# Unrolling the query, key, value stage, with its first rows handed in and the scan's first chunk loaded by it

**Profile.** How to read it: one execution, slowest core, us unless ns; L and a number is a source line. 1 busy time by engine, 2 the same in 40 slices (tenths; PEclk the granted TensorE clock), 3 DMA queues, 4 the chain that set the end, 5 groups by cost and what they waited for, 6 DMA issues and landing times. The chain is left out here.

```text
span 2311.8 us, 45080 instructions
## 1 busy us (share of the span) xinstructions
PE 2015.0 (87%) x15568; PEld 1338.3 (58%) x15568; DVE 1634.2 (71%) x3677; ACT 1182.4 (51%) x2232; POOL 796.4 (34%) x645
## 2 busy tenths in 40 slices
PE   6989998889996884889899899744899999889998
PEld 3646665556564553667777677533565665555655
DVE  6786676667874773788888888723567676666885
ACT  3543235553322674888888888721342334654322
POOL 3435750007641442233222332211231763003661
PEclk9999999999998996999999999967899999999999
DMA  4551118982214444111111110042020114994120
GB/s 173 197 181 59 57 41 185 213 189 58 62 37 160 164 155 156 35 45 41 41 43 47 46 41 24 13 143 104 19 65 27 40 50 92 215 213 125 54 65 25
DMA packets 249554, 213.82 MB, mean 92 GB/s; under 512 B 154252, under 2 KB 213204, under 8 KB 249392
## 3 DMA queue, kind: packets, MB, share of 16 engines
q1 hardware_dynamic: 226352, 173.82, 27.2%
q0 software_dynamic: 18432, 21.07, 3.2%
q10 hardware_dynamic: 4608, 16.78, 1.8%
HBM read 93.99 MB, written 113.34 MB: 90 GB/s over the span
## 5 line engine op out<-in xcount | busy, mean ns | idle before, releaser
L825 PE MATMUL ffn_gu<-ffn_x_hi,w_cut 128*128 128x512 bf16 x1920 | 615.2, 382 | 5.6 <-ACT ffn_sg L647 3.1
L647 ACT ACTIVATE ffn_sg<-ffn_gu 128x512 f32<-128x512 f32 x240 | 143.0, 596 | 538.6 <-PE ffn_gu L825 538.5
L1860 ACT ACTIVATE scan_arena<-scan_ps 128x512 bf16<-128x512 f32 (+4 forms) x640 | 329.5, 579 | 77.6 <-PE scan_ps L1930 49.9
L825 PE MATMUL ffn_gu<-ffn_x_lo,w_cut 128*128 128x512 bf16 x960 | 366.8, 382 | 0.0
L563 POOL DMA_INDIRECT ffn_arena<-ys,ffn_r_idx x192 | 205.9, 1072 | 459.6 <-DMA ys<-ffn_slot_temps 368.8
L863 PE MATMUL ffn_out<-w_cut,ffn_h_hi 128*128 128x256 bf16 x1920 | 327.4, 273 | 19.2 <-DVE ffn_h_lo L1164 18.6
L1149 DVE TENSOR_TENSOR ffn_su<-ffn_sg,ffn_gu 128x512 f32<-128x512 f32 x240 | 164.6, 686 | 216.8 <-PE ffn_gu L825 207.6
L825 PEld LDWEIGHTS ffn_gu<-ffn_x_hi,w_cut 128*128 128x128 bf16 x1920 | 190.4, 99 | 211.8 <-issue 11.0
L863 PE MATMUL ffn_out<-w_cut,ffn_h_lo 128*128 128x256 bf16 x960 | 261.6, 272 | 0.0
L1930 PE MATMUL scan_ps<-scan_arena 128*128 128x128 bf16 x2688 | 238.8, 220 | 13.5 <-ACT scan_arena L1860 9.5
L555 POOL DMA_INDIRECT xs<-ffn_arena,ffn_r_idx x192 | 197.8, 1030 | 128.4 <-issue 85.3
(11 more groups left out here) (255 smaller groups left out, 3831.2 us busy)
## 6 DMA issues: line engine op xcount, KB each, us to landing
ys<-ffn_slot_temps SPq DMA_DIRECT2D x128, 256.0 KB, 3.0
xs<-ffn_arena ACTq DMA_DIRECT2D x32, 512.0 KB, 2.8
cols<-qkv_cols SPq DMA_DIRECT2D x8, 1536.0 KB, 5.4
ffn_slot_temps<-ffn_w_dram SPq DMA_DIRECT2D x12, 768.0 KB, 4.6
rows<-qkv_rows SPq DMA_DIRECT2D x8, 1036.0 KB, 8.6
scan_rows<-rows SPq DMA_DIRECT2D x32, 259.0 KB, 2.9
scan_cols<-cols SPq DMA_DIRECT2D x32, 256.0 KB, 2.7
ffn_slot_temps<-down_s_dram SPq DMA_DIRECT2D x16, 384.0 KB, 3.5
```

What stands on the lines that cost most here:

```text
L647: nc.scalar.activation(sg[:, f % 2, :], g_ps[f % 2][:, :], ACT.Silu)\
L825: ins = nc.tensor.matmul(out[:, :], w(v, f, a, kk), xp[:, b.j, kk, :], start=(kk == 0 and n == 0), stop=(kk == KK - 1 and n == 2))
L1860: return nc.scalar.activation(out, in_, ACT.Copy, scale=scale)
```

**Old kernel.**

| | us |
|---|---|
| time, median of 3 runs | 2313.24 (2311.0 to 2313.93) |
| the profiled execution, its own time | 2313.72 |
| span of its trace | 2311.8 |
| last TensorE work of the first experts stage ends | 712.1 |
| qkv stage, first load issued | 717.52 |
| scan, first product | 897.78 |
| rows<-qkv_rows, 8 stores of 1036 KB, issue to landing (median) | 8.6 |
| cols<-qkv_cols, 8 stores of 1536 KB, issue to landing (median) | 5.4 |
| scan_cols<-cols, 32 loads of 256 KB, issue to landing (median) | 2.7 |

**Computes.**

```python
x = x + 0.5 * ffn(layernorm(x))
x = x + attn(layernorm(x))
x = x + 0.5 * ffn(layernorm(x))

def attn(x, ...):
    qkv = silu(x @ W_qkv)
    q = q / (norm(q) + 1e-5); k = k / (norm(k) + 1e-5)
    lr = softplus(x @ W_lr + b_lr + BASE_LR_INV)      # 6 rates per token
    # scan over 8 chunks of 64 tokens per sequence and head
    (w0, w1, w2), out = scan(step, (w0, w1, w2), (q, k, v, lr0, lr1, lr2))
    ...
```

**Patch.**

- The blocks of the qkv stage are unrolled and run in the order 4, 0, 2, 6, 1, 3, 5, 7.
- Block 4 is normalized in the last dense block of the first experts stage, in a tile (`t.xn`) that both stages share; the qkv stage begins with its transposes, and its weights are the first transfer.
- Exp and Ln of the rates are taken once, for all 32 tiles, near the stage's end; the rates stay in SBUF (`fast.rates`), and the scan reads its own from there with a transfer of 24 bytes per row.
- Rows and columns are kept in rings of 6 and 4 tiles and stored tile by tile.
- The first chunk of each scan unit is loaded back during the qkv stage; the scan's own first loads go.
- The norms of the fast weights, before at the stage's end, are spread over three blocks.

```diff
+            def moments_of_handed():
+                mine = x_in[:, HANDED % 2, :, :]
+                dve.wait_ge(y_ready, HANDED + 2)
...
+            def normalize_handed():
+                dve.wait_ge(rstd_ready, NB + NS_ + 1)
...
-                {}]
+                {4: [(moments_of_handed,)], 14: [(normalize_handed,)]} if first else {}]
...
+QKV_ORDER = (4, 0, 2, 6, 1, 3, 5, 7)
...
-            load(0, 0)
             sp.dma_start(w[:, :, :], w_qkv.rearrange("p (k n) -> p k n", k=KK)).then_inc(w_in, 16)
+            load(1)
             sp.dma_start(bias[:, :], b_lr.to_broadcast([P, RATES])).then_inc(w_in, 16)
-            load(1, 1)
+            load(2)
...
+            for g in range(TILES):
+                store(g)
+                i = g // TPB
+                if g % TPB == 1 and i + 3 < NBLK:
+                    sp.wait_ge(xn_ready, i + 2)
+                    load(i + 3)
+                if g % TPB == 3 and 4 <= i < 6:
+                    for n in range(2):
+                        first_chunk((i - 4) * 2 * TPB + n * TPB)
...
-            over_blocks(act, in_turn(products, transposes, prepare, (rate_exps, rate_logs)))
...
+                if g == TILES - 3:
+                    act.wait_ge(rate_args, 1)
+                    nc.scalar.activation(rate_abs[:, :, :], rate_abs[:, :, :], ACT.Exp, scale=-1.0)\
+                        .then_inc(rate_exped, 1)
+                if g == TILES - 2:
+                    act.wait_ge(rate_exped, 1)
+                    nc.scalar.activation(rate_abs[:, :, :], rate_abs[:, :, :], ACT.Ln, bias=1.0)\
+                        .then_inc(rate_lns, 1)
...
+                if 3 <= i < 6:
+                    fast_lengths(i - 3)
+            rates()
...
-                sp.dma_start(rows[:, p, :], rows_in[row]).then_inc(loaded[p], 16)
+                sp.dma_start(rows[:, p, 0:2 * D], rows_in[row]).then_inc(loaded[p], 16)
+                sp.dma_start(rows[:, p, 2 * D:], fast.rates[:, bass.ds(row * RATES, RATES)]).then_inc(loaded[p], 16)
...
-                load_kv(p, p * CHUNKS)
-            for p in range(UNITS):
-                load_q(p, p * CHUNKS)
+                sp.sem_inc(loaded[p], 48)
+                sp.sem_inc(q_loaded[p], 16)
```

More of the change, by code:

```diff
@@ L54 @@
 NS = (3.4375, -4.78125, 2.03125)
[L55 removed]
+SCAN_VECTOR_STEPS = 52
 class Steps:
@@ L89, in __init__ @@
         self.j, self.blocks, self.tiles, self.uses = j, blocks, tiles, uses
[L92 to L120, removed]
 def constants(nc, t, sem, gate_dram):
@@ L610, in _ @@
                 fetch(k)
+                if first and k == RT - 2:
+                    root_of_handed()
                 if k == 0:
@@ L1015, in normalize @@
                 ins.then_inc(xn_ready, 1)
+            def moments_of_handed():
+                mine = x_in[:, HANDED % 2, :, :]
+                dve.wait_ge(y_ready, HANDED + 2)
+                for tt in range(TPB):
+                    own.done(V.bn_stats(stats[:, tt, :], mine[:, tt, :]))
+                own.settle()
+                own.done(V.memset(pad[:, :], 0.0))
+                for tt in range(TPB):
+                    own.done(V.bn_aggr(mean_var[:, tt, :], stats[:, tt, :]))
+                own.settle()
+                V.tensor_scalar(var_eps[:, :], mean_var[:, :, 1], EPS, None, ALU.add).then_inc(var_ready, 1)
+            def normalize_handed():
+                dve.wait_ge(rstd_ready, NB + NS_ + 1)
+                for tt in range(TPB):
+                    own.done(V.tensor_scalar(xn[:, tt, :], x_in[:, HANDED % 2, tt, :], mean_var[:, tt, 0:1],
+                                             rstd[:, tt:tt + 1], ALU.subtract, ALU.mult))
+                own.settle()
             def bcast(ap, n):
@@ L1330, in qkv @@
         rstd = sb("rstd", [P, TPB])
-        xn = sb("xn", [P, TPB, D])
+        xn = t.xn
         xT = sb("xT", [P, KK, BLK])
-        rows = sb("rows", [P, 2, TPB, QKV + RATES])
-        cols = sb("cols", [P, 2, TPB, QKV])
+        rows = sb("rows", [P, R_ROWS, QKV])
+        cols = sb("cols", [P, R_COLS, QKV])
         square = sb("square", [P, 2, 4, P])
@@ L1353, in qkv @@
         x_loaded = [sem(f"x_loaded{j}") for j in range(2)]
-        stored = [sem(f"stored{j}") for j in range(2)]
+        rows_stored = [sem(f"rows_stored{r}") for r in range(R_ROWS)]
+        cols_stored = [sem(f"cols_stored{r}") for r in range(R_COLS)]
         var_ready = sem("var_ready")
@@ L1376, in qkv, with row_of @@
         block = ctx.enter_context(nc.Block())
[L1379 to L1403, removed]
+        def row_of(g):
+            return QKV_ORDER[g // TPB] * TPB + g % TPB
@@ new lines, in in_turn @@
+        def in_turn(products, transposes, prepare):
+            products(0)
+            products(1)
+            for i in range(NBLK):
+                g, more = i * TPB, i + 1 < NBLK
+                products(g + 2)
+                transposes(g)
+                products(g + 3)
+                if more:
+                    prepare(i + 1)
+                transposes(g + 1)
+                if more:
+                    products(g + 4)
+                transposes(g + 2)
+                if more:
+                    products(g + 5)
+                transposes(g + 3)
@@ L1405, in _ @@
         @block.sync
         def _(sp):
[L1407 to L1415, removed]
@@ L1417, in _, with load, store @@
-            load(0, 0)
+            def load(i):
+                sp.dma_start(x_in[:, i % 2, :, :], x1[QKV_ORDER[i]].rearrange("p (t d) -> p t d", t=TPB))\
+                    .then_inc(x_loaded[i % 2], 16)
+            def store(g):
+                sp.wait_ge(unit_done, g + 1)
+                sp.dma_start(rows_out[row_of(g)], rows[:, g % R_ROWS, D:]).then_inc(rows_stored[g % R_ROWS], 16)
+                sp.wait_ge(cols_out, g + 1)
+                sp.dma_start(turned_out[row_of(g)], cols[:, g % R_COLS, :]).then_inc(cols_stored[g % R_COLS], 16)
@@ L1418, in _, with first_chunk @@
+            def first_chunk(g):
+                u = row_of(g) // CHUNKS
+                sp.wait_ge(rows_stored[g % R_ROWS], 16 * (g // R_ROWS + 1))
+                sp.wait_ge(cols_stored[g % R_COLS], 16 * (g // R_COLS + 1))
+                sp.dma_start(fast.cols[:, u, :], turned_out[row_of(g)]).then_inc(fast.first[u], 16)
+                sp.dma_start(fast.rows[:, u, 0:2 * D], rows_out[row_of(g)]).then_inc(fast.first[u], 16)
             sp.dma_start(w[:, :, :], w_qkv.rearrange("p (k n) -> p k n", k=KK)).then_inc(w_in, 16)
+            load(1)
@@ L1436, in _, with prepare @@
+            for r in range(R_ROWS):
+                sp.wait_ge(rows_stored[r], 16 * len(range(r, TILES, R_ROWS)))
+            for r in range(R_COLS):
+                sp.wait_ge(cols_stored[r], 16 * len(range(r, TILES, R_COLS)))
         @block.gpsimd
         def _(pool):
-            def prepare(b):
-                pool.wait_ge(var_ready, b.blocks + 1)
+            def prepare(i):
+                pool.wait_ge(var_ready, i)
                 nc.gpsimd.tensor_tensor(rstd[:, :], var_eps[:, :], t.minus_half[:, 0:TPB], ALU.pow)\
@@ L1441, in prepare @@
                     .then_inc(rstd_ready, 1)
[L1443 to L1448, removed]
-                    .then_inc(norm_done, 1)
@@ L1451, in body, with lengths @@
[L1451 to L1465, removed]
+            def lengths(g):
+                qk = rows[:, g % R_ROWS, 0:4 * P].rearrange("p (a d) -> p a d", a=4)
+                pool.wait_ge(silu_done, g + 1)
+                nc.gpsimd.tensor_tensor(square[:, g % 2, :, :], qk, qk, ALU.mult).then_inc(squared, 1)
+                pool.wait_ge(norm2_done, g + 1)
+                nc.gpsimd.tensor_tensor(norm[:, g % 2, :], norm2[:, g % 2, :], t.half[:, 0:4], ALU.pow)\
+                    .then_inc(norm_done, 1)
@@ L1467, in _, with x_turn_read @@
+            for g in range(TILES):
+                if g % TPB == 2 and g // TPB + 1 < NBLK:
+                    prepare(g // TPB + 1)
+                lengths(g)
+                if g == TILES - TPB:
+                    pool.wait_ge(fast_norm2, 3)
+                    nc.gpsimd.tensor_tensor(fast.w_norm[:, :], norm2_of_fast[:, :], t.half[:, 0:3 * HEADS],
+                                            ALU.pow).then_inc(fast_norm, 1)
         @block.scalar
         def _(act):
-            def x_turn_read(b):
+            def x_turn_read(i):
@@ L1470, in x_turn_read @@
                 for kk in range(KK):
-                    act.wait_ge(x_turned, b.blocks * 2 + (kk + 1))
+                    act.wait_ge(x_turned, i * KK + kk + 1)
                     nc.scalar.activation(xT[:, kk, :], x_turn[kk][:, :], ACT.Copy).then_inc(xT_ready, 1)
[L1474 to L1479, removed]
-                    .then_inc(silu_done, 1)
@@ L1482, in transposes @@
[L1482 to L1485, removed]
-                    .then_inc(cols_out, 1)
-            def rate_exps(b):
-                act.wait_ge(rate_args, b.blocks + 1)
```

(152 more changed lines are left out.)

112 lines of the change are left out of this document (35 added, 77 removed).

**After the run.** The kernel now needs 0.65% less time.

The changed kernel takes 2297.84 us (median of 4 runs, 2296.88 to 2298.56) against 2313.34 us before (median of 4 runs): a ratio of 0.9935, 95% interval 0.9917 to 0.9952, so 15.5 us less. The span of its trace is 2295.1 us, 16.7 us less than the 2311.8 of before.

| stretch | before, us | after, us | saved | forecast |
|---|---|---|---|---|
| launch to the qkv stage's first issue | 717.52 | 714.22 | 3.30 | -1.5 |
| first issue to first product | 10.60 | 8.14 | 2.46 | 4.5 |
| first product to the second block's first transposes | 15.90 | 15.94 | -0.04 | - |
| from there to the last block's first transposes: six blocks | 114.78 | 109.69 | 5.09 | 8, for seven blocks |
| from there to the issue of the last column store | 26.17 | 27.57 | -1.40 | in the row above |

A forecast was written before the change was run, and what follows sets the result against it. No engine was taken as full: a chain through VectorE, GpSimd, ScalarE and back to TensorE bounds the stage, with transfer waits at both ends. 4.5 - 1.5 + 10.5 - 2.5 + 9 = 20 us saved, so 2293 us, range 2284 to 2303.

The forecast's parts named there:

- the end of the query-key-value stage: Last row store's issue to the scan's first product: 12.4 us becomes about 4 with the barrier, 9 us saved.
- The start: qkv stage, first load's issue to first product: 10.6 us becomes 6, waiting only for the weights; 4.5 us saved.
- The blocks: qkv blocks without four ScalarE table loads of 1.28 us each: 1.5 us saved a block, 10.5 us over seven.
- two waits of TensorE: In qkv blocks: the 1.03 us wait for ScalarE's copies goes, the 2.09 us for next rows shrinks about half a microsecond.
- The norms of the fast weights: Six VectorE steps of 0.69 us, moved from the qkv stage's end into three blocks ahead of the moments: 2.5 us charged.
- The first experts stage: Moments and normalizing of handed rows as VectorE work in its last dense block, where TensorE sets the pace: 1.5 us stall.
- The rival: Scan's third load per chunk: 28 later loads each holding their unit 1.5 us, 42 us, 2335 us; given little, slower 0.03.

**Why the prediction was right, and which of its terms were not.**

**The main cause.** Most of the gain is the end of the query-key-value stage, from the issue of its last column store to the scan's first product: 12.81 us before, 3.74 after, 9.07 of the 15.2 us that the stage lost. The forecast gave 9 us for it, because the last block's rows were stored late and whole and the scan then had to load its first chunk back. Both parts were put back one at a time: with the last block stored in large transfers after its last column the interval was 9.46 us, 5.72 more; with the scan loading its own first chunk it was 6.99 us, 3.25 more. Together these are 8.97 us. The kernels took 2305.1 and 2301.3 us, where the changed one takes 2297.8. How much of the 5.72 us is the size of the last stores, and how much that they were issued late, was not separated.

**The start, forecast at 4.5 us, gave 2.5.** The first rows, normalized ahead of the stage and handed in, were to leave only the weights to wait for. The mechanism was right: the handed rows are transposed at once, and without handing in the first product came 10.59 us after the first issue instead of 8.14. Wrong was what sets the start then. The forecast said "the first product then waits for the weights, now the first transfer" and took 6 us for it; the weights landed after 4.3 us, but the same wait covers the bias, 3 KB issued behind a block of 512 KB, and these landed after 7.2. With the bias issued first it landed after 2.6 us, and the first product came 5.38 us after the first issue, within the 6 us of the forecast.

**The blocks, forecast at 1.5 us each for seven, gave 1.2 us each for six.** The forecast was that without the four table loads of a block on ScalarE two waits of TensorE would go or shrink: the one of 1.03 us for ScalarE's copies, and the one for the next block's rows, "by about half a microsecond". Most of the saving is shown to come from the table loads: with the same loads put back and nobody reading their results, a block at the full clock went from 17.13 to 17.96 us, 0.83 of the 1.2, and the kernel took 2304.8 us. The forecast also had the path right, the SiLU that feeds the chain to the normalized rows. VectorE waits for a SiLU ahead of the next block's moments (the mean and variance of its rows); with the table loads put back it waited 1.84 us there instead of 0.61, the moments started 0.83 us later, and from them over the root and the normalizing to the next block's transposes it was 5.28 us either way. Wrong was to price this by adding up TensorE's two waits. TensorE has to wait for the next block's rows in any case, so its wait for ScalarE's copies only takes from that one: the copies' wait of 1.03 us went, and the wait for the rows was 2.09 us before and is 2.27. The last block, the seventh, gained nothing: it became 1.4 us longer, at a mean granted clock of 0.81 against 0.86. In four of the other kernels it took 26.25 or 26.26 us at 0.85 to 0.87, as long as the 26.17 before, so the 1.4 us go with the clock.

**The norms of the fast weights, charged at 2.5 us, cost 4.2 in the blocks.** The forecast named the mechanism, VectorE steps ahead of the moments, but charged less than the 4.1 us that the six steps take. They are paid in full: two steps of 0.69 us delay the moments in each of three blocks, and TensorE's wait for the rows goes from 2.27 to 3.71 us. Two of these blocks are longer by 1.46 and 1.33 us at the same clock, and the third is put at 1.45 by its wait. Without the norms all six blocks took 17.13 or 17.14 us, the granted clock was 1.00 in each, and the kernel took 2291.7 us, 6.1 us less than with them. What this has above the 4.2 us is not shown to be the norms': with them two of the six blocks were at 0.91, and one of these two lies ahead of the norms.

**The first experts stage, charged at 1.5 us for a stall, cost 0.14.** The charge was for the moments and the normalizing of the handed rows, done there by VectorE. From one store of that stage to its last it was 87.95 us with this work in between and 87.81 without it; TensorE was busy all of the 60 us from 640 to 700, so the work beside it did not reach the end. The stage ended 3.3 us earlier than before in the trace, which does not come from the handed rows: with nothing handed in it ended as early, and the difference had come about ahead of their work.

**The rival, 28 small loads in the scan that would each hold it back by 1.5 us, did not come true.** They landed in 2.4 to 3.0 us, issued a chunk ahead; the scan took 623.5 us against 622.9.

Added up, the forecast's stage would have lost 21.5 us and it lost 15.2: 2.0 us short at the start and 4.3 in the blocks, with the end as forecast. The measured 2297.8 us are 4.8 above the forecast of 2293 and inside the range of 2284 to 2303. Two things narrowed the miss by luck: the charge of 1.5 us for the first stage wasn't due, and by an estimate from the blocks' lengths 2.2 us of what the blocks gained is the clock, at 0.91 in four of six blocks before and in two after.

What stays open: 0.35 us of the 1.2 us per block (small VectorE steps of the rates or the loops); in which block the granted clock falls, which differs between traces of nearly the same order of work and is worth about 1.3 us each time; and whether the norms would have cost less at the stage's end. Before, their root ended there 4.9 us after the issue of the last column store (889.91 against 884.97), while the last row store, 8.7 us from issue to landing, was still under way; the scan's first product now comes 3.74 us after that issue. No run put them back.

**What to carry to other kernels.**

At the seam between two stages look for what the last store and the first load wait for: storing by tile, sending what is ready first, and loading the next stage's first input while this one still runs gave more here than emptying the engines inside the loop. Taking 5.5 us of work off an engine in each block was worth only 0.83 us here, the delay of the one result that the loop's chain waited for, and work that moves from a seam into the loop was paid in full where it stood ahead of the chain that the loop runs by. A wait that covers several transfers ends with the last of them to land, and that was the smallest here, 3 KB issued behind a large one.

**What the runs showed of the hardware that was not expected.**

Blocks with the same work differed in the granted clock, most of them behind a long wait of TensorE. The kernel squares and sums the fast weights in two VectorE steps in each of three blocks. In all five traces with these steps and no table loads beside them, the first wait of 3.71 us for the next block's rows was followed by a block at 0.91 (19.9 us instead of 18.6), and in four of the five the block after that was at 0.91 too (19.8 instead of 18.5). Without the steps (one trace) the waits stayed at 2.27 us, and the same blocks were at 1.00. The wait is not all, though: ahead of the three blocks, with waits of 2.27 us, none to two of three blocks were at 0.91 in these traces, and which ones differs between kernels whose order there is the same. Either way a block at 0.91 was 1.2 to 1.4 us longer than one at 1.00 with the same instructions. So part of what a wait costs may be paid after it; no run changed the wait alone, and this is not shown.

The transfer of 24 bytes per partition from SBUF to SBUF, 3 KB in all, took 2.5 us to land, hardly less than the 2.7 us of the 256 KB of columns loaded beside it.
